# Scores with the queries' high and low parts on two halves of the partitions, half stores at the end, value matmuls ahead of xn's transposes

**Trace summary.** The page is one execution under the profiler, slowest core; times in us unless marked ns, Lnnn a source line. Parts: engine busy times, 40 slices in busy tenths (PEclk is TensorE's granted clock), DMA queues, the critical chain, the costliest instruction groups (busy, mean ns, idle before and its releaser), DMA issues.

```text
span 624.2 us, 13544 instructions
## 1 busy us (share of the span) xinstructions
PE 593.4 (95%) x4000; PEld 527.8 (85%) x4000; DVE 483.5 (77%) x1172; ACT 312.5 (50%) x637; POOL 243.0 (39%) x354
## 2 busy tenths in 40 slices
PE   3999999999999999999999999999999999999994
PEld 2898998989899899898878888888888888888883
DVE  4786879797978888886587678888887888846665
ACT  3344657677675758576664443443333333323221
POOL 3459303535261707162728314444444444410000
PEclk9899999999999999999999999999999999999997
DMA  6301222525267524058659663333333333268984
GB/s 214 95 2 34 70 101 68 171 68 171 68 238 264 183 93 155 19 203 296 207 197 327 206 226 101 107 103 109 104 107 99 99 107 104 80 200 294 312 270 135
DMA packets 58794, 93.76 MB, mean 150 GB/s; under 512 B 5768, under 2 KB 48008, under 8 KB 56424
## 3 DMA queue, kind: packets, MB, share of 16 engines
q1 hardware_dynamic: 49584, 70.45, 34.8%
q0 software_dynamic: 7136, 19.96, 9.2%
q10 hardware_dynamic: 2008, 2.52, 1.2%
HBM read 54.09 MB, written 38.83 MB: 149 GB/s over the span
## 4 chain that ended last, share of the span: by engine, by line
PE 73%; DVE 11%; ACT 7%; issue 5%; DMA 2%; POOL 1%; SPq 0%; DVEq 0%; ACTq 0%; POOLq 0%
PE ps L1465 49%; PE ps L1545 9%; PE ps L1534 5%; ACT xn L772 3%; PE ps L1458 3%; PE ps L1752 2%; PE ps L1775 2%; DVE prob L1097 2%; PE ps L1588 2%; DVE attnT L1009 2%; DVE gf L1305 1%; ACT we_sb L833 1%; ACT probT L765 1%; DMA xs<-xs_scratch 1%; DMA maskr_i<-in_mask_rows 1%
## 5 line engine op out<-in xcount | busy, mean ns | idle before, releaser
L736 POOL DMA_INDIRECT ys_scratch<-ye,yidx x71 | 69.6, 980 | 109.8 <-DMA ys_scratch<-ye,yidx 82.8
L1465 PE MATMUL ps<-we_sb,xsT 128*128 x426 | 110.3, 394 | 0.7 <-issue 0.7
L1465 PE MATMUL ps<-x2t_sb,sw_sb 128*128 128x512 f32 (+1 forms) x384 | 93.2, 392 | 0.0
L1465 PEld LDWEIGHTS ps<-we_sb,xsT 128*128 128x128 f32 x426 | 75.2, 188 | 13.2 <-issue 0.9
L1465 PEld LDWEIGHTS ps<-x2t_sb,sw_sb 128*128 128x128 f32 x384 | 70.1, 188 | 13.3
L947 ACT ACTIVATE hT<-ps 128x256 fp32r<-128x256 f32 x71 | 27.3, 385 | 106.7 <-PE ps L1775 106.7
L674 POOL DMA_INDIRECT xs_scratch<-scaled,posi x64 | 67.0, 1047 | 26.3 <-issue 17.1
L1545 PE MATMUL ps<-vblk,probT 128*128 128x102 f32 x640 | 76.1, 274 | 0.0
L1545 PEld LDWEIGHTS ps<-vblk,probT 128*128 128x128 f32 x640 | 74.6, 192 | 0.7
L765 ACT ACTIVATE probT<-ps 128x512 f32<-128x512 f32 (+1 forms) x96 | 46.8, 522 | 46.6 <-PE ps L1534 46.3
L1383 DVE TENSOR_TENSOR hb<-ps,b_sb 128x512 f32<-128x512 f32 x71 | 49.1, 692 | 25.6 <-PE ps L1465 25.6
(11 more groups left out here) (168 smaller groups left out, 1025.2 us busy)
## 6 DMA issues: line engine op xcount, KB each, us to landing
xs<-xs_scratch SPq DMA_DIRECT2D x71, 130.0 KB, 2.1
x2t_scratch<-x2T SPq DMA_DIRECT2D x8, 1024.0 KB, 4.5
x2t_sb<-x2t_scratch SPq DMA_DIRECT2D x7, 1024.0 KB, 7.4
xa<-in_x SPq DMA_DIRECT2D x8, 512.0 KB, 6.0
xr<-in_x SPq DMA_DIRECT2D x8, 512.0 KB, 4.8
x_scratch<-x SPq DMA_DIRECT2D x8, 512.0 KB, 3.2
we_sb<-in_w SPq DMA_DIRECT2D x8, 512.0 KB, 5.9
y_a<-ys_scratch SPq DMA_DIRECT2D x8, 512.0 KB, 5.1
```

The costliest lines, as they stand in the source:

```text
L736: pool.indirect_dma_start(ys_d, bass.IndirectOffsetOnAxis(yidx[:, t % NY:t % NY + 1], 0), ye[:, j, :], None).then_inc(y_out[j].sem, 16)
L1465: ins = nc.tensor.matmul(o, lhsT(a), rhs(b), start=first and n == 0, stop=last and n == len(PASSES) - 1, **kw)
```

**Starting point.**

| what | value |
|---|---|
| median of three runs (lowest to highest) | 629.08 us (627.17 to 630.64) |
| the profiled execution | 626.02 us, span 624.2 us |
| granted TensorE clock, mean | 0.991 |
| TensorE matmuls | 593.4 us busy (95%), 4,000 |
| TensorE weight loads | 527.8 us (85%), 4,000 |
| VectorE | 483.5 us (77%), 1,172 |
| ScalarE | 312.5 us (50%), 637 |
| GpSimd | 243.0 us (39%), 354 |
| chain that ended last | TensorE 73%, VectorE 11%, ScalarE 7%, issue 5%, DMA 2% |

**Task.**

```python
# x (4, 1024, 256), ctx (4, 77, 256), 16 heads of 16
xn = layernorm(x)
q, k, v = xn @ Wq.T + bq, ctx @ Wk.T + bk, ctx @ Wv.T + bv       # split into heads
scores = where(mask == 0, -1e9, q @ k.T / 4)                     # 77 keys a head
x1 = x + (softmax(scores) @ v) @ Wo.T + bo
x2 = layernorm(x1)
# the two best of 8 experts by softmax(x2 @ gate_w.T), weight w each
y = sum over the two: (silu(x2*w @ w1.T + b1) @ w2.T + b2) * (x2*w @ w3.T + b3)
z = (silu(x2 @ sw1.T) * (x2 @ sw2.T)) @ sw3.T                    # shared expert, 512 wide
out = x1 + y + z
```

**Change tried.** Three parts. First, the scores: `qT[:, g, c]` now holds four heads (`g`), their high part on the 64 partitions where they stand in `q`, and their low part on the other 64. The high keys are laid on both halves of the partitions (`kvf`, in the place of `kval` and `kfill`, by four copies of half the partitions), so one matmul with them gives high by high and low by high; a second with the low keys gives high by low. Each matmul stays inside one group of four heads. ScalarE and VectorE write each half of `qT` by two instructions of 64 partitions.

Second, the values of batches 2 and 3 are multiplied before the first transposes of `xn` instead of behind them.

Third, the end: for "b" groups y + x1 is formed before the shared part is ready, the shared part is added from PSUM in two halves, each stored by itself; the "a" sums and the loads move, the loop over groups is unrolled, and in the last group TensorE makes the up projections 2 and 3 before the down projections 1, 2 and 3.

The diff (a constant's offset and the names of two semaphores left out):

```diff
@@ -144,8 +145,8 @@
         kraw = sb1("kraw", [P, DC, B, SK])
-        kval = sb1("kval", [P, DC, B, SK])
-        kfill = sb1("kfill", [P, DC, B, SK])
+        kvf = sb1("kvf", [P, 2, DC, B, SK])
+        kval, kfill = kvf[:, 0], kvf[:, 1]
         kT = sb1("kT", [P, DC, B, SK])
@@ -276,6 +277,8 @@
         rowhead = cst[:, C_ROWH:C_ROWH + HH]
+        rowhead4 = cst[:, C_ROW4:C_ROW4 + HH].rearrange("p (g h) -> p g h", g=2)
+        HALVES = (slice(0, P // 2), slice(P // 2, P))
         headmask = cst[:, C_HEADM:C_HEADM + NCH * CH_HEADS]
@@ -550,28 +553,29 @@
-            def after(k, to_come):
-
+            def store_b(k):
+                for c in range(DC):
+                    zx_ok.wait(sp, k + NB, c)
+                    sp.dma_start(rows(out_g, k + NB)[:, 2 * c:2 * c + 2, :], r_b[:, 2 * c:2 * c + 2, :]
+                                 ).then_inc(rb_out.sem, 16)
+
+            load_b(NB)
+            load_a(0)
+            for k in range(NB):
+                if k:
+                    store_b(k - 1)
+                if k < NB - 1:
+                    wb_ok.wait(sp, k)
+                    load_b(k + NB + 1)
+                    load_x1(k + NB + 1)
                 ra_ok.wait(sp, k)
                 sp.dma_start(rows(out_g, k), r_a[:, :, :]).then_inc(ra_out.sem, 16)
-                if to_come:
+                if k < NB - 1:
                     load_a(k + 1)
-                    if to_come > 1:
-                        ab_done.wait(sp, k + NB)
-                        load_x2t(k + NB + 2)
-                    zx_ok.wait(sp, k + NB)
-                    load_x1(k + NB + 1)
-                rb_ok.wait(sp, k)
-                sp.dma_start(rows(out_g, k + NB), r_b[:, :, :]).then_inc(rb_out.sem, 16)
-                if to_come:
-                    load_b(k + NB + 1)
-
-            load_a(0)
-            load_b(NB)
-            with sp.Fori(0, NB - 2) as k:
-                after(k, 2)
-            after(NB - 2, 1)
-            after(NB - 1, 0)
+                if k < NB - 2:
+                    ab_done.wait(sp, k + NB)
+                    load_x2t(k + NB + 2)
+            store_b(NB - 1)
             ra_out.wait(sp, NB - 1)
@@ -633,6 +637,9 @@
                 made(nc.gpsimd.tensor_tensor(lo, full, f32(hi), ALU.subtract))
+                for g, src in enumerate(HALVES):
+                    for dst in HALVES:
+                        made(nc.gpsimd.tensor_copy(kvf[dst, g, :, 1:B, :].bitcast(F32R), kT[src, :, 1:B, :]))
@@ -648,11 +655,14 @@
                 for c in range(DC):
-                    for hl, k in ((HI, khi), (LO, klo)):
-                        last = nc.gpsimd.tensor_tensor(
-                            kbd[:, b, hl, c, :].rearrange("p (h k) -> p h k", k=SK),
-                            f32(k[:, c, b, :]).unsqueeze(1).broadcast_to([P, HH, SK]),
-                            rowhead.unsqueeze(2).broadcast_to([P, HH, SK]), ALU.mult)
+                    nc.gpsimd.tensor_tensor(
+                        kbd[:, b, HI, c, :].rearrange("p (g h k) -> p g h k", g=2, k=SK),
+                        kvf[:, :, c, b, :].unsqueeze(2).broadcast_to([P, 2, HH // 2, SK]),
+                        rowhead4.unsqueeze(3).broadcast_to([P, 2, HH // 2, SK]), ALU.mult)
+                    last = nc.gpsimd.tensor_tensor(
+                        kbd[:, b, LO, c, :].rearrange("p (h k) -> p h k", k=SK),
+                        f32(klo[:, c, b, :]).unsqueeze(1).broadcast_to([P, HH, SK]),
+                        rowhead.unsqueeze(2).broadcast_to([P, HH, SK]), ALU.mult)
                 last.then_inc(s_kbd, 1)
@@ -886,8 +896,10 @@
                         q_done.wait(act, s + 1, c)
-                        nc.scalar.activation(qT[:, HI, c, :], GB[c][:, :], ACT.Identity,
-                                             bias=bq_sb[:, c:c + 1]).then_inc(q_hi.sem, 1)
+                        for g, r in enumerate(HALVES):
+                            last = nc.scalar.activation(qT[r, g, c, :], GB[c][r, :], ACT.Identity,
+                                                        bias=bq_sb[r, c:c + 1])
+                        last.then_inc(q_hi.sem, 1)
             steps(step)
@@ -1044,6 +1056,12 @@
+            def first_keys_twice():
+                for g, src in enumerate(HALVES):
+                    for dst in HALVES:
+                        last = nc.vector.tensor_copy(kvf[dst, g, :, 0, :].bitcast(F32R), kT[src, :, 0, :])
+                link(last)
+
             def other_sums():
@@ -1051,11 +1069,14 @@
                     dve.wait_ge(s_cst, 16)
-                for hl, k in ((HI, khi), (LO, klo)):
-                    last = nc.vector.tensor_tensor(
-                        kbd[:, 0, hl, c, :].rearrange("p (h k) -> p h k", k=SK),
-                        f32(k[:, c, 0, :]).unsqueeze(1).broadcast_to([P, HH, SK]),
-                        rowhead.unsqueeze(2).broadcast_to([P, HH, SK]), ALU.mult)
+                nc.vector.tensor_tensor(
+                    kbd[:, 0, HI, c, :].rearrange("p (g h k) -> p g h k", g=2, k=SK),
+                    kvf[:, :, c, 0, :].unsqueeze(2).broadcast_to([P, 2, HH // 2, SK]),
+                    rowhead4.unsqueeze(3).broadcast_to([P, 2, HH // 2, SK]), ALU.mult)
+                last = nc.vector.tensor_tensor(
+                    kbd[:, 0, LO, c, :].rearrange("p (h k) -> p h k", k=SK),
+                    f32(klo[:, c, 0, :]).unsqueeze(1).broadcast_to([P, HH, SK]),
+                    rowhead.unsqueeze(2).broadcast_to([P, HH, SK]), ALU.mult)
                 if c == DC - 1:
@@ -1223,6 +1244,7 @@
                     weight_low(wq_sb, wq_raw, 1)
+                    first_keys_twice()
                 elif front:
@@ -1261,9 +1283,11 @@
                         q_hi.wait(dve, s + 1, c)
-                        nc.vector.scalar_tensor_tensor(qT[:, LO, c, :], GB[c][:, :], bq_sb[:, c:c + 1],
-                                                       f32(qT[:, HI, c, :]), ALU.add, ALU.subtract
-                                                       ).then_inc(q_lo.sem, 1)
+                        for g, r in enumerate(HALVES):
+                            last = nc.vector.scalar_tensor_tensor(qT[HALVES[1 - g], g, c, :], GB[c][r, :],
+                                                                  bq_sb[r, c:c + 1], f32(qT[r, g, c, :]),
+                                                                  ALU.add, ALU.subtract)
+                        last.then_inc(q_lo.sem, 1)
                 if att:
@@ -1419,35 +1443,34 @@
-            def shared_sum_b(k):
-                shared_sum(k + NB, lambda: rb_ok.wait(dve, k - 1))
-
             def sum_b(k):
                 yb_in.wait(dve, k)
                 nc.vector.tensor_tensor(s_b[:, :, :], y_b[:, 0], y_b[:, 1], ALU.add).then_inc(sb_ok.sem, 1)
                 sb_ok.wait(dve, k)
-                zx_ok.wait(dve, k + NB)
+                x1_in.wait(dve, k + NB)
+                nc.vector.tensor_tensor(zx[:, :, :], s_b[:, :, :], x1_sb[:, :, :], ALU.add).then_inc(wb_ok.sem, 1)
+
+            def out_b(k):
+                wb_ok.wait(dve, k)
                 rb_out.wait(dve, k - 1)
-                nc.vector.tensor_tensor(r_b[:, :, :], s_b[:, :, :], zx[:, :, :], ALU.add).then_inc(rb_ok.sem, 1)
-
-            def after(k, first):
+                for c in range(DC):
+                    z_acc.wait(dve, k + NB, IC - 1 + c)
+                    nc.vector.tensor_tensor(r_b[:, 2 * c:2 * c + 2, :], zx[:, 2 * c:2 * c + 2, :],
+                                            ZB[c][:, :].rearrange("p (t d) -> p t d", d=D),
+                                            ALU.add).then_inc(zx_ok.sem, 1)
+
+            xz_out.wait(dve, NB - 1)
+            for k in range(NB):
                 for i in range(IC):
                     gated(k + NB, i)
-                    if i == 0 and not first:
-                        shared_sum_b(k - 1)
+                    if i == 0 and k:
+                        out_b(k - 1)
                     gated_low(k + NB, i)
-                    if i == 0 and not first:
-                        sum_b(k - 1)
-                    if i == 2:
+                    if i == (0 if k else 2):
+                        sum_b(k)
+                    if i == (3, 2, 2, 1)[k]:
                         sum_a(k)
-
-            xz_out.wait(dve, NB - 1)
-            after(0, True)
-            after(1, False)
-            with dve.Fori(2, NB) as k:
-                after(k, False)
-            shared_sum_b(NB - 1)
-            sum_b(NB - 1)
+            out_b(NB - 1)
@@ -1505,14 +1528,19 @@
                 def score(o, half, c0, c1):
-                    return product(o, lambda hl: qT[:, hl, half, t * P:(t + 1) * P],
-                                   lambda hl: kbd[:, b, hl, half, c0:c1].rearrange("p a n -> p (a n)"))
+                    g = c0 // (HH // 2 * SK)
+                    for hl in (HI, LO):
+                        ins = nc.tensor.matmul(o, qT[:, g, half, t * P:(t + 1) * P],
```

(35 more changed lines are left out.)

**Predicted.** TensorE, busy 95% of the span, was taken to bound the kernel almost everywhere. Steps gain 2 us, the front loses 0.5, the end gains 4.8: about 6 us, so 623 us, range 615 to 629.5.

**After the run.** Change in run time: +1.1%.

The changed kernel takes 635.14 us (median of seven runs, 631.74 to 639.54) against 627.6 us before (seven runs, 627.15 to 630.64): the ratio is 1.0113, 95% interval 1.0080 to 1.0145, so it is slower by about 1.1%.

The account below looks back on a forecast made before the run.

Parts of the forecast that it names:

- The scores save 0.5 us a tile: Attention steps: 10 matmuls instead of 12 take an estimated 1.4 us a tile instead of about 1.9, 0.5 us less.
- Of four tiles' savings only 1.0 us a step comes through: Attention steps: TensorE waits for VectorE's gapless run, so tiles 0 and 1 lose their savings; tiles 2 and 3 keep 1.0 us.
- The later q costs 0.7 us a step: Before each step's scores: doubled q stages end about 1.1 us late, 0.7 us later than VectorE's softmax started.
- gaining 0.3 us: Each attention step: net gain of 0.3 us, about 2 us over eight steps.
- The front loses 0.5 us: Before the first scores: 3.34 us of value matmuls leave; doubled q stages and four key copies take that back, 0.5 us lost.
- The end gives 4.8 us: After the routed slots: about 2 us of TensorE idle time hidden, last additions and store shortened; 4.8 us gained in all.
- The prediction's other case: Late q's full 1.1 us every step, savings swallowed: 9 us, front 1 us, less 4.8 us; about 634 us; slower: 0.09.

**Why the prediction was wrong: the price of the second q instructions, in the steps and in front.**

The main cause of the measured 1.1% is the layout that the new scores need. To put the high and low parts of q on two halves of the partitions, ScalarE and VectorE write q by twice as many instructions, each as long as one over all partitions (0.69 and 0.77 us). With these put back to whole instructions and everything else of the change kept, the kernel took 616.1 us instead of 635.1 us. With only these doubled in the kernel before, it took 649.9 us instead of 628.4 us.

Point by point, each step of the prediction and what became of it:

- **The scores save 0.5 us a tile: right.** Ten matmuls take 1.39 us (212.46 to 213.85 us in the kernel with q whole) where twelve took 1.90 us, 0.51 us less.
- **Of four tiles' savings only 1.0 us a step comes through, as VectorE is the limit after a step's first scores: too low.** With q written whole the steps fell from 32.85 to 31.46 us, so 1.39 of 2.04 us came through.
- **The later q costs 0.7 us a step: this step failed, a term that came out at more than twice its size.** It costs 1.57 us (33.03 less 31.46 us), and 1.5 us in the kernel before (34.34 less 32.85 us). The prediction saw that both engines' work doubles and let q end 1.1 us too late for the scores. Measured, it delays them by 1.5 us: counted from the start of the second half of q's matmuls, the step's first scores start after 5.15 us instead of 3.63. VectorE's four instructions run end to end for 3.06 us and begin only when ScalarE's first two are done, 1.46 us after the first began, so the second half of q also queues behind the doubled first half. The softmax's first maximum comes 5.99 us instead of 4.61 us after the same start, 1.38 us late and not 0.7. Net, a step loses 0.17 us instead of gaining 0.3 us.
- **The front loses 0.5 us, as 3.34 us of value matmuls leave it and the doubled q stages and key copies take their time back: this step failed too, and by more.** The doubled stages cost 2.5 us between xn's transposes and the first scores (10.54 us against 8.07 us with q written whole), the key copies 0.1 us (8.07 us against 7.98 us with the old scores). The moved matmuls gave nothing: with them back in their old place this stretch took 10.55 us. They were booked at 3.34 us from a stretch where the granted clock was 0.66 (window from 15 to 20 us); at clock 1.00 the eight take 1.89 us, and moved away they leave a wait of 1.64 us for the transposes. That the two profiles differ by only 1.04 us in the start of the first scores, near the 0.5 us forecast, is luck, as that slow stretch delayed the kernel before.
- **The front's other cost, the clock, stood nowhere in the sum.** The wait of 2.56 us for q ahead of the first scores was followed by a granted clock at its lower level, 0.50, in whole windows from 30 to 40 us with TensorE busy all the time. The first step took 39.7 us where the next took 33.0 us, which makes up most of the 7.0 us by which the first two steps grew. With that wait filled by six unread products (twelve matmuls) the stretch was 4.7 us shorter and the kernel took 631.3 us. The prediction summed durations of rows and asked nowhere what an idle TensorE does to the rows that follow. The Trainium skill ("TensorE: Matmul & The Clock Gate", "What's actually happening") says that the clock is gated by how busy the engine has been; by that rule a wait can cost more than its own length. The filled wait agrees (1.00 in the windows from 25 to 35 us), while the windows from 30 to 40 us, at 0.50 though busy for 5.00 of 5.00 us, are not what one would expect by it.
- **The end gives 4.8 us: nearly right.** The last stretch fell from 76.54 to 71.95 us, 4.6 us; it is 71.8 to 72.0 us in the other runs with the new end. The old scores with the moved values and the new end gave 623.3 us, the time that was forecast for the whole change, by coincidence.
- **The prediction's other case, in which the change is slower, gave 634 us, next to the measured 635 us, but by another sum.** It had the delay's full 1.1 us in every step with all savings swallowed, 9 us. The five full steps measured lose 0.9 us together, and the largest part of the loss in the attention is the fall of the clock in front, about 6.5 us by estimate, which that sum did not have.

Two parts stay open. First, the same wait was followed by a long fall of the clock in three traces with the new scores (0.50 in whole windows), and by a short one in the trace of the kernel before with only its q instructions doubled (0.66 in the window from 25 to 30 us, then 1.00). What decides between them is not shown.

Second, the routed slots, which the change does not touch, took 4.0 us longer in the profiled execution, with 5.3 us instead of 1.6 us of waits for the load of routed rows. In the profiles of the six other kernels they took 188 to 194 us, against 190.1 after and 186.0 before, and the longest was in the kernel with the old scores, whose median was 623.3 us. So they vary by more than the difference; why was not tried. Without them the stretches of the two profiled executions add up to a loss of 4.7 us, while the medians differ by 7.5 us.

**What to carry to other kernels.**

Before splitting a pass over the partitions to suit TensorE's layout, count its instructions, not its elements: on ScalarE and VectorE half the partitions cost a whole instruction here, and if the next stage waits for the last one, all of it beyond the slack is latency (here 0.69 us of ScalarE and 0.77 us of VectorE for each half, with 0.5 us of slack). Count, too, that the second half queues behind the first, and set the slack beside the sum, before any saving is booked.

A wait of TensorE is not only its own length. Where one stands early in a kernel, look at the granted clock of the windows behind it, and try the time with the wait filled before choosing another schedule. Look at the clock of a row, too, before booking its length as a saving: 3.50 us of matmuls here were 1.89 us of work.

Independent gains in one change hide each other: 4.6 us at the end were real, and the change as a whole was still slower. Each part is worth its own run.

**What was unexpected of the hardware.**

After the wait in front the granted clock stayed at 0.50 in windows that were busy for 5.00 of 5.00 us (30 to 35 and 35 to 40 us) and reached 1.00 again only in the window from 45 us. After a wait of the same length (2.57 us), with the old scores behind it, it was 0.66 in one window and 1.00 in the next.

The executions of the four kernels with this wait had mean clocks of 0.978 to 0.994, most of them below the 0.991 to 0.999 of the kernel before in the two sets of the experiments. It shows less clearly in the spread of their times: 7.8 us with the whole change and 4.0 us with the values back in their old place, against 5.0 us in the kernel before in the larger of these sets.
